# Gate rows through DRAM in the FFN stage, and row products ahead of the turned products in the gates stage

**Trace summary.** One profiled execution on the slowest core, in us unless ns is written; L12 is line 12 of the kernel. 1 busy time (PEld: TensorE's weight loads), 2 busy tenths in 40 slices (PEclk: granted clock), 3 DMA queues, 4 the chain that ended last, 5 costly groups with the idle time before them and its releaser, 6 DMA issues. The chain is left out here.

```text
span 2311.2 us, 71879 instructions; the slowest of 8 cores (2294.4 to 2311.2 us)
## 1 busy us (share of the span) xinstructions
PE 1916.9 (83%) x32428; PEld 1356.4 (59%) x32428; DVE 1323.3 (57%) x1281; ACT 1637.7 (71%) x2235; POOL 740.0 (32%) x415
## 2 busy tenths in 40 slices
PE   5579977663999998898998765888888888869998
PEld 3469934332777777777776642333333333348998
DVE  5577468795999999899999472000000000034765
ACT  4586356554998989797865166999999999943222
POOL 3000000001999999999999030000000000000000
PEclk8699987755999999999999886999999999977999
DMA  3001032235444444454542422000000000011221
GB/s 115 0 1 42 30 138 108 84 105 155 122 121 108 121 107 116 121 148 128 148 126 78 154 89 90 26 27 26 26 26 25 24 25 25 25 46 37 74 80 41
DMA packets 109570, 178.36 MB, mean 77 GB/s; under 512 B 14048, under 2 KB 72952, under 8 KB 107024
## 3 DMA queue, kind: packets, MB, share of 16 engines
q1 hardware_dynamic: 109264, 173.77, 25.6%
HBM read 119.92 MB, written 52.94 MB: 75 GB/s over the span
## 5 line engine op out<-in xcount | busy, mean ns | idle before, releaser
L1316 POOL TENSOR_TENSOR s_hc<-s_h,s_crep 128x768 f32<-128x768 f32 x384 | 688.1, 1878 | 13.0 <-DVE s_h L1347 12.5
L1906 ACT ACTIVATE s_probs<-s_ps 128x1536 f32<-128x1536 f32 (+1 forms) x512 | 623.5, 1369 | 21.0 <-PE s_ps L1962 20.3
L1347 DVE TENSOR_TENSOR_SCAN s_h<-s_decay,s_carry,s_ps 128x768 f32<-128x768 f32 x256 | 441.8, 1793 | 15.9 <-PE s_ps L1178 15.3
L1178 PE MATMUL s_ps<-s_diag,s_duT 128*32 128x128 f32 x13824 | 407.8, 275 | 39.6 <-issue 19.8
L1178 PEld LDWEIGHTS s_ps<-s_diag,s_duT 128*32 128x32 f32 x13824 | 388.1, 111 | 73.9 <-issue 44.9
L1289 ACT ACTIVATE s_decay<-s_delta,s_rates 128x768 f32<-128x768 f32 x384 | 357.1, 931 | 87.5 <-DVE s_h L1347 76.2
L1978 PE MATMUL s_ps<-s_probs,vaug 128*3 128x288 f32 (+7 forms) x6912 | 393.2, 337 | 0.0
L1930 DVE COPY s_y<-s_ps 128x288 f32<-128x288 f32 x64 | 29.3, 458 | 588.9 <-PE s_ps L1978 588.9
L1954 PEld LDWEIGHTS s_ps<-s_q,s_k 21*128 21x128 bf16 x3456 | 96.3, 93 | 334.7 <-ACT s_probs L1906 296.6
L1954 PE MATMUL s_ps<-s_q,s_k 21*128 21x288 bf16 (+8 forms) x3456 | 202.0, 251 | 91.0 <-ACT s_probs L1906 85.6
L1347 DVE TENSOR_TENSOR_SCAN s_h<-s_decay,s_ps 128x768 f32<-128x768 f32 x128 | 214.0, 1734 | 19.6 <-PE s_ps L1178 14.3
(11 more groups left out here) (241 smaller groups left out, 2646.2 us busy)
## 6 DMA issues: line engine op xcount, KB each, us to landing
s_delta<-delta SPq DMA_DIRECT2D x92, 384.0 KB, 4.7
expert_raw<-in_W_dram SPq DMA_DIRECT2D x16, 1024.0 KB, 7.1
s_k<-kparts SPq DMA_DIRECT2D x128, 81.0 KB
u<-s_u SPq DMA_DIRECT2D x8, 1152.0 KB, 4.6
delta<-s_big SPq DMA_DIRECT2D x8, 1152.0 KB, 4.4
duT<-xpad SPq DMA_DIRECT2D x16, 576.0 KB, 3.5
s_duT<-duT SPq DMA_DIRECT2D x24, 384.0 KB, 3.9
s_crep<-bc SPq DMA_DIRECT2D x96, 96.0 KB, 2.8
```

The source lines that it names most:

```text
L1178: last = nc.tensor.matmul(drive(n)[STRIP * s:STRIP * (s + 1), k * P:(k + 1) * P], duT[:, q % 3, k, STRIP * g:STRIP * (g + 1)], diag[:, dia ...
L1316: pool.tensor_tensor(hc[:, n % RING, :], h[:, n % RING, :], crep[:, m, :], ALU.mult).then_inc(weighted, 1)
L1347: dve.tensor_tensor_scan(h[:, n % RING, :], decay[:, n % DECAYS, :], drive(n), before, ALU.mult, ALU.add).then_inc(scanned, 1)
L1906: act.activation(probs[:, n % PROBS, :, 0:width], ps[:, at:at + UNIT_BANKS, 0:width], ACT.Exp, scale=HEAD_DIM ** -0.5).then_inc(probs_done, 1)
```

**Timings so far.**

| | us |
|---|---|
| median of 3 timed runs (lowest to highest) | 2374.51 (2323.72 to 2398.09) |
| the profiled execution, its own time | 2313.64 |
| its span on the slowest core (all cores 2294.4 to 2311.2) | 2311.2 |
| PE (TensorE) busy | 1916.9 (83%) |
| ACT (ScalarE) busy | 1637.7 (71%) |
| DVE (VectorE) busy | 1323.3 (57%) |
| POOL (GpSimd) busy | 740.0 (32%) |
| gates stage, from its first steps to its last turned products | 333.5 to 548.8 |
| FFN stage, from its first load to the end | 2046.7 to 2311.2 |

**Computes.**

```python
# gates of the scan, for each direction
x = silu(dwconv(x, conv_w, conv_b, (D_CONV - 1, 0)))          # u
xd = jnp.einsum('bdl,kd->bkl', x, xproj_w)                    # 48 rows: dt (16), Bm (16), Cm (16)
delta = jax.nn.softplus(jnp.einsum('brl,dr->bdl', dt, dtproj_w) + dtproj_b[None, :, None])
# selective_scan needs delta, delta * u, Bm and Cm

# experts (D = 256, H = 1024, E = 8)
gate_logits = xf @ Wg + bg
top_w, top_i = jax.lax.top_k(gate_logits, 2)
top_w = jax.nn.softmax(top_w, axis=-1)
w_dense = jnp.sum(jax.nn.one_hot(top_i, E, dtype=xf.dtype) * top_w[..., None], axis=1)
for e in range(E):
    h = jax.nn.gelu(xf @ W1[e] + b1[e], approximate=False)
    out = out + w_dense[:, e:e + 1] * (h @ W2[e] + b2[e])
```

**Change tried.** In the FFN stage the turned gates (8 x 576) are stored to DRAM and read back to all 128 partitions; `b2` is loaded as columns, one per channel tile and expert, and enters as the scalar of the weighing. The `spread` and bias products, their copies and additions go away. The gates are turned ahead of the first expert's output products, not behind them. In the gates stage the row products of the second direction, and their copies, stand ahead of the preceding tile's turned products, and two Silu of ScalarE move behind the first Ln.

```diff
@@ gates_stage @@
         for i in range(TILES + 1):
+            SIDE += [("xd", c) for c in XD_AT.get(i, ())]
             if i:
                 SIDE += [("du", TURNS * (i - 1) + part) for part in range(TURNS)]
-            SIDE += [("xd", c) for c in XD_AT.get(i, ())]
...
@@ TensorE @@
-                if i:
-                    turn(i - 1)
                 for c in XD_AT.get(i, ()):
...
                     last.then_inc(xd_mm, 1)
+                if i:
+                    turn(i - 1)
@@ ScalarE @@
-            silu(1, 2)
...
-                    if i == 0:
-                        silu(1, 3)
...
                     act.activation(logw[:, slot, :], e[:, slot, :], ACT.Ln, bias=1.0).then_inc(log_done, 1)
+                    if i == 0:
+                        silu(1, 2)
+                        silu(1, 3)
...
+                for c in XD_AT.get(i, ()):
+                    rows(1, c)
                 if i:
                     keep_turned(i - 1)
-                for c in XD_AT.get(i, ()):
-                    rows(1, c)
@@ ffn_stage, loads @@
-        b2 = sb("b2", [EXPERTS, DIM])
+        b2 = sb("b2", [P, CT, EXPERTS])
...
+            for a in range(CT):
+                for e in range(EXPERTS):
+                    sp.dma_start(b2[:, a, e:e + 1],
+                                 w["b2"][e, a * P:(a + 1) * P].rearrange("(p o) -> p o", o=1)).then_inc(b2_in, 16)
             for e in range(1, EXPERTS):
+                if e == 2:
+
+                    sp.wait_ge(gatesT_done, 2)
+                    sp.dma_start(gates_dram, gatesT[:, :]).then_inc(gates_out, 16)
+                    sp.wait_ge(gates_out, 16)
+                    sp.dma_start(gate_rows[:, :, :], gates_dram.rearrange("(o e) n -> o e n", o=1)
+                                 .broadcast_to([P, EXPERTS, OWN])).then_inc(rows_in, 16)
                 if e >= 2:
 
                     sp.wait_ge(w_split, e - 1)
@@ TensorE @@
-                pe.wait_ge(gatesT_done, 2)
-
-                for n in range(2 * EXPERTS):
-                    if n >= 2 * H_SLOTS:
-
-                        pe.wait_ge(spread_done, n - 2 * H_SLOTS + 1)
-                    nc.tensor.matmul(ps[:, spread_bank(n), 0:OWN_HALF], spread[:, n // 2, :],
-                                     gatesT[:, half_cols(n % 2)], start=True, stop=True).then_inc(spread_mm, 1)
-                pe.wait_ge(spread_done, 2 * EXPERTS)
-                for n, (a, half) in enumerate(HALVES):
-                    nc.tensor.matmul(ps[:, n, 0:OWN_HALF], b2[:, a * P:(a + 1) * P], gatesT[:, half_cols(half)],
-                                     start=True, stop=True).then_inc(bias_mm, 1)
-                pe.wait_ge(bias_done, len(HALVES))
...
+                    if n == HT:
+                        pe.wait_ge(gatesT_done, 2)
...
                 if e:
 
-                    pe.wait_ge(weighted_done, e)
+                    pe.wait_ge(weighted_done, CT * e)
                 else:
 
                     pe.wait_ge(gap_done, 1)
+                    turn_gates()
...
                 last.then_inc(out_mm, 1)
-                if e == 0:
-                    gating()
@@ VectorE @@
-                if e + 1 < EXPERTS:
-                    split_weights(e + 1)
                 if e == 0:
                     for half in range(2):
                         dve.wait_ge(gatesT_mm, half + 1)
                         dve.tensor_copy(gatesT[:, half_cols(half)], ps[0:EXPERTS, half, 0:OWN_HALF]).then_inc(gatesT_done, 1)
+                if e + 1 < EXPERTS:
+                    split_weights(e + 1)
+                if e == 0:
                     dve.wait_ge(acc_done, len(HALVES))
-                    for n, (a, half) in enumerate(HALVES):
-                        dve.wait_ge(bias_mm, n + 1)
-                        part = acc[:, a, half_cols(half)]
-                        dve.tensor_tensor(part, ps[:, n, 0:OWN_HALF], part, ALU.add).then_inc(bias_done, 1)
-                    dve.wait_ge(bias_done, len(HALVES))
-
-                    dve.wait_ge(spread_done, 2 * EXPERTS)
+                    dve.wait_ge(b2_in, 16 * CT * EXPERTS)
+                    dve.wait_ge(rows_in, 16)
                 dve.wait_ge(out_mm, e + 1)
-                sums = ps[:, OUT_BANK:OUT_BANK + 2 * CT, 0:OWN_HALF]
-                rows = gate_rows[:, e, :].rearrange("p (o h n) -> p o h n", o=1, h=2).broadcast_to([P, CT, 2, OWN_HALF])
-                dve.tensor_tensor(weighted[:, :, :].rearrange("p a (h n) -> p a h n", h=2),
-                                  sums.rearrange("p (a h) n -> p a h n", a=CT), rows, ALU.mult).then_inc(weighted_done, 1)
-                dve.wait_ge(weighted_done, e + 1)
+                rows = gate_rows[:, e, :].rearrange("p (h n) -> p h n", h=2)
+                for a in range(CT):
+                    dve.scalar_tensor_tensor(weighted[:, a, :].rearrange("p (h n) -> p h n", h=2),
+                                             ps[:, OUT_BANK + 2 * a:OUT_BANK + 2 * a + 2, 0:OWN_HALF], b2[:, a, e:e + 1],
+                                             rows, ALU.add, ALU.mult).then_inc(weighted_done, 1)
+                dve.wait_ge(weighted_done, CT * (e + 1))
                 dve.tensor_tensor(acc[:, :, :], acc[:, :, :], weighted[:, :, :], ALU.add).then_inc(added, 1)
```

More of the change, by code:

```diff
@@ L1993, in _, with ffn_stage @@
                             sums(gang, u, j)
-def ffn_stage(nc, w, y, own, expert_weights, out, out_stored):
+def ffn_stage(nc, w, y, own, expert_weights, gates_dram, out, out_stored):
     with ExitStack() as ctx:
@@ L2023, in ffn_stage @@
         b_gate = sb("b_gate", [P, EXPERTS])
-        b2 = sb("b2", [EXPERTS, DIM])
+        b2 = sb("b2", [P, CT, EXPERTS])
         ident = sb("ident", [P, P])
         iota = sb("iota", [P, EXPERTS])
-        spread = sb("spread", [EXPERTS, EXPERTS, P])
         logits = sb("logits", [ROWS, RT, EXPERTS])
@@ L2049, in ffn_stage @@
         ps = ctx.enter_context(nc.psum_tensor("s7_ps", [P, 8, BANK], FP32))
-        proj_in, weights_in, w_in = sem("proj_in"), sem("weights_in"), sem("w_in")
+        proj_in, weights_in, w_in, b2_in = sem("proj_in"), sem("weights_in"), sem("w_in"), sem("b2_in")
         y_done, proj_mm, t_done, stat_done, std_done, xn_done = (
@@ L2055, in ffn_stage @@
             sem("exp_done"), sem("gates_done"))
-        gatesT_mm, gatesT_done, bias_mm, bias_done = sem("gatesT_mm"), sem("gatesT_done"), sem("bias_mm"), sem("bias_done")
-        spread_mm, spread_done = sem("spread_mm"), sem("spread_done")
+        gatesT_mm, gatesT_done, gates_out, rows_in = sem("gatesT_mm"), sem("gatesT_done"), sem("gates_out"), sem("rows_in")
         h_mm, h_done, out_mm, weighted_done, added = (
@@ L2071, in w2 @@
             return part[:, s, EXPERT_HALF + j * DIM + a * P:EXPERT_HALF + j * DIM + (a + 1) * P].bitcast(FP32R)
-        def spread_bank(n):
-            return n % (2 * H_SLOTS)
         @block.sync
@@ L2081, in _ @@
                              (b_gate[:, :], w["bg"].rearrange("(o c) -> o c", o=1).broadcast_to([P, EXPERTS])),
-                             (b2[:, :], w["b2"]), (ident[:, :], w["ident"]), (iota[:, :], w["iota"][:, 0:EXPERTS]),
-                             (spread[:, :, :], w["spread"]), (b1[:, :, :], w["b1_cols"].rearrange("e p h -> p e h"))):
+                             (ident[:, :], w["ident"]), (iota[:, :], w["iota"][:, 0:EXPERTS]),
+                             (b1[:, :, :], w["b1_cols"].rearrange("e p h -> p e h"))):
                 sp.dma_start(dst, src).then_inc(weights_in, 16)
+            for a in range(CT):
+                for e in range(EXPERTS):
+                    sp.dma_start(b2[:, a, e:e + 1],
+                                 w["b2"][e, a * P:(a + 1) * P].rearrange("(p o) -> p o", o=1)).then_inc(b2_in, 16)
             for e in range(1, EXPERTS):
+                if e == 2:
[4 more added lines that the diff above has]
+                                 .broadcast_to([P, EXPERTS, OWN])).then_inc(rows_in, 16)
                 if e >= 2:
@@ L2113, in transposed @@
                     last.then_inc(done, 1)
-            pe.wait_ge(weights_in, 16 * 7)
+            pe.wait_ge(weights_in, 16 * 5)
             pe.wait_ge(t_done, RT // 2)
@@ L2127, in _, with turn_gates @@
             last.then_inc(gate_mm, 1)
-            def gating():
+            def turn_gates():
                 pe.wait_ge(gates_done, 1)
@@ L2193, in _ @@
             act.activation(std[:, :], mv[:, :, 1], ACT.Sqrt, bias=eps[:, 0:1]).then_inc(std_done, 1)
-            act.wait_ge(weights_in, 16 * 7)
+            act.wait_ge(weights_in, 16 * 5)
             for e in range(EXPERTS):
@@ L2207, in _ @@
                                    ACT.Gelu, bias=b1[:, e, j:j + 1]).then_inc(h_done, 1)
[L2208 to L2212, removed]
         @block.vector
@@ L2253, in _ @@
                 dve.tensor_copy(acc[:, a, half_cols(half)], ps[:, n, 0:OWN_HALF]).then_inc(acc_done, 1)
-            dve.wait_ge(weights_in, 16 * 7)
+            dve.wait_ge(weights_in, 16 * 5)
```

(3 more changed lines are left out.)

**After the run.**

| | before | after |
|---|---|---|
| median of 4 timed runs each (lowest to highest), us | 2353.76 (2323.72 to 2398.09) | 2318.39 (2289.04 to 2348.32) |
| the profiled execution, us | 2313.64 | 2289.04 |
| mean of the eight core spans, us | 2302.5 | 2274.5 |

The account below looks back on a forecast made before the run. TensorE was taken to set the end of the FFN stage. FFN about -21 us and gates stage -8 sum to -29, from 2313.64 to about 2285, 2290 timed; range 2270 to 2350, within 2% at 0.74.

Parts of the forecast that it names:

- The stretch between the two experts goes away, 20.7 us: FFN stage, TensorE between first expert's output and second's hidden products: removing spread and bias products and copies saves 20.7 us.
- The block behind it no longer runs at the lower clock, 2.8 us: FFN stage, second expert's hidden products: 12.80 us instead of 15.62, as TensorE goes on without a pause.
- A wait for the eighth hidden tile and the turned gates cost 1.5 us: FFN stage, ahead of the first output product: an added wait, estimated at 1.5 us.
- The gates copied ahead of the weight split, 0.8 us, within slack: FFN stage: copying the gates ahead of the weight split adds 0.8 us; that split has slack.
- 1 us allowed for the landing of the rows: FFN stage, first weighing: rows land about 10 us after the copy, near when wanted; 1 us allowed.
- About 6.5 us at one tile and 2.5 at the next in the gates stage, 8 taken: Gates stage: row products fill TensorE's idle time, saving 6.5 and 2.5 us; -8 us taken, as lower clock may halve it.
- The way to the other side, rows that land late, about 2320 us: FFN stage: late rows make VectorE delay second expert's splits, third expert's weights queue, later experts start late; about 2320 us.

**Why the prediction was right.**

The main cause: the 32 spread products and 8 bias products with their copies and additions stood on TensorE between the first and the second expert for 20.73 us (2102.34 to 2123.07, on the slowest core), and TensorE sets the end of that stage. With the FFN half of the change alone (gates through DRAM, b2 as the scalar of the weighing) the stage took a mean of 242.6 us instead of 263.6. The smaller cause is the order in the gates stage, 7.5 us. The forecast was 29 us less in all, from 2313.64 to about 2285 and 2290 as the timed figure; the ratio of 0.986 is 32 us of 2313.64, the mean of the core spans fell by 28.0, and the two executions behind the ratio took 2289.04 and 2290.52 us. That is 1.4% faster, inside the 2% that the forecast held most likely. That the sum came out within an us has some luck in it: between kernels with the same instructions in the gates stage its mean fell by anything from 6.5 to 10.6 us.

- *The stretch between the two experts goes away, 20.7 us.* Right, to its full length: the second expert's hidden products start at the end of the first output block. Over the eight cores the stretch was 17.7 us on one and 20.5 to 20.9 on the others, 20.3 on average.
- *The block behind it no longer runs at the lower clock, 2.8 us.* Right: 12.80 us instead of 15.62 (on average 2.5 us over the eight cores). The mean granted clock was 0.55 in the spread products and 0.50 in the bias products, whose inputs lie on 8 partitions, although TensorE counted as busy for 14.31 of 14.80 us of the former. With the bias products alone put back, straight behind a full block, the 8 took 2.15 us instead of 4.22. So of the 23.5 us of these two terms at least 4.9 were the lower clock, an estimate from 4.22 - 2.15 and 15.62 - 12.80. The Trainium skill ("TensorE: Matmul & The Clock Gate", What's actually happening) says that the throttled state is the default and that activity releases it. The return to 1.00 within the hidden block behind the stretch agrees; the fall is not explained by it, as TensorE counted as busy for 97% of the spread products, and why the clock fell there stays open.
- *A wait for the eighth hidden tile and the turned gates cost 1.5 us.* Right: the wait and the turned gates take 1.57 us of the chain, and the first output block starts 1.5 us later, counted from the stage's start, on core 0 after than on core 5 before. The means of the eight cores differ by 1.0 us.
- *The gates copied ahead of the weight split, 0.8 us, within slack.* Right: the copies are not on the chain of the whole change (core 0), and behind them nothing waited for the weight split.
- *1 us allowed for the landing of the rows.* Over-sized, though the landing itself came as forecast, 10.2 us behind the copies (only 18 KB go out, in 1.5 us; the 2.36 MB are what comes back). With the whole change they landed in 8.6 to 9.2 us on every core, on core 0 0.7 us ahead of the weighing, and by the late cores of other runs (last point of this list) up to 3.6 us of lateness would have cost nothing. What was there and not in the sum is the weighing in two instructions, 1.55 us at the end instead of 1.37. The sum of these terms on the two cores, -20.73 - 2.82 + 1.5 + 0.18 = -21.9, is within 0.1 us of what the stage lost there (264.3 to 242.5).
- *About 6.5 us at one tile and 2.5 at the next in the gates stage, 8 taken.* Right: 6.2 and 2.4 us in the profile of the whole change, 6.4 and 3.6 with the gates half of the change alone, which gave a ratio of 0.994. The rest of the stage moves by a few us from one execution to the next with the same instructions: over the five kernels that have the new order its mean was 196.9 to 201.0 us, against 207.5. It goes with TensorE's clock: the twelve products for the fifth tile's steps took 4.7 to 5.9 us on some cores and 8.04 on others, at a granted clock of 0.50 where it was read, and on the latter that tile came 2 to 3 us later. The prediction had no term for the two moved Silu, and none was needed: they brought the first tile 2 us sooner and made the next step 2.0 us longer, and with the two put back the stage took the same 196.9 us.
- *The way to the other side, rows that land late, about 2320 us.* It did not happen, but the path that it named is real and near. With the rows read from DRAM twice the stage took 10.4 us more. With the FFN half alone the landing took 13.35 us on one core, and about 0.95 us was lost behind it. The forecast of about 2320 us for this way was not tried as such; where the weighing began 4.3, 8.9 and 13.35 us late, TensorE idled 0.67, 5.26 and 9.70 us, so late rows cost nothing up to 3.6 us, and then at least an us for each us. The Trainium skill ("DMA: Bandwidth & Descriptors", Latency and other measured facts) puts the latency of HBM at 0.2 us on average and 2 us at high load; no run here measures that latency by itself. The spread of 8.4 to 13.35 us for one and the same transfer is wider than those 2 us, and which traffic makes it was not tried.

**What to carry to other kernels.**

Small products that only spread or add something still cost TensorE their full time when they stand between two blocks of its main work, and the clock that falls meanwhile is paid again in the block behind: read the granted clock of that block too, before pricing what a removal brings. A price read at the lower clock does not hold for the same product elsewhere (4.22 us against 2.15). When the data goes by DRAM instead, look at which engine waits for the landing and what stands behind that wait on the same engine: here it was not the block of 12.80 us that gave the slack but what stood behind the wait on VectorE, and it was 3.6 us.

**What the runs showed of the hardware.**

- The same read of 2304 KB to 128 partitions landed in 8.4 to 9.2 us on most cores. In two of the four profiled executions that have it, the first read took 9.8 to 13.35 us on some cores while others stayed at 8.4 to 8.9; the two others had no such core.
- TensorE's mean granted clock was 0.55 in a stretch that the profile shows as 97% busy, made of products with 8 partitions of input. It had been 1.00 in the output block ahead, and 0.98 in the first 1.5 us of the stretch. On another core the same 32 products took 11.28 us instead of 14.34, as the clock fell later.
- A stop of TensorE costs more than its length: behind 9.70 us of idle time, 24 products took 6.09 us at a granted clock of 0.51. Behind 0.67 us of idle time the granted clock was 1.00.
- 16 loads of b2's columns, each of 128 elements of 4 bytes, took 7.85 us of the issuing queue (core 0), and moved the issue of the second expert's weights from 3.7 to 10.7 us behind the stage's first load. Nothing waited for it.
